# Second attention and experts of a two-layer kernel: rotation from PSUM, sums copied by banks, stores on another queue, five result places, block-wise waits

**Profile.** The page is one execution under the profiler, slowest core; times in us unless marked ns, Lnnn a source line. Parts: engine busy times, 40 slices in busy tenths (PEclk is TensorE's granted clock), DMA queues, the critical chain, the costliest instruction groups (busy, mean ns, idle before and its releaser), DMA issues.

```text
span 3420.0 us, 55954 instructions; the slowest of 8 cores (3367.7 to 3420.0 us)
## 1 busy us (share of the span) xinstructions
PE 3025.7 (88%) x22044; PEld 1933.3 (57%) x22044; DVE 841.2 (25%) x1267; ACT 1048.7 (31%) x1496; POOL 841.7 (25%) x945
## 2 busy tenths in 40 slices
PE   7997569999999999968777777875999999999997
PEld 4543256766856766733334444543776776776774
DVE  5417610201201111106663322222111110111110
ACT  5325512211212122114544555751212212212211
POOL 0004431212322222114444223123122222122120
PEclk9999779999999999988997888987999999999999
DMA  8347378999999999971103100125989999999992
GB/s 180 54 79 192 105 116 143 146 157 161 150 156 161 156 161 155 153 142 29 31 24 72 63 32 32 48 52 112 173 132 162 153 159 163 160 154 160 158 164 36
DMA packets 136698, 413.50 MB, mean 121 GB/s; under 512 B 33664, under 2 KB 34048, under 8 KB 135760
## 3 DMA queue, kind: packets, MB, share of 16 engines
q0 software_dynamic: 105232, 355.06, 62.2%
q1 hardware_dynamic: 31200, 54.73, 5.9%
HBM read 634.29 MB, written 67.83 MB: 205 GB/s over the span
## 4 chain that ended last, share of the span: by engine, by line
PE 79%; DVE 7%; DMA 4%; issue 4%; ACT 3%; POOL 1%; another core or an unknown queue 1%; DVEq 0%; SPq 0%; ACTq 0%; POOLq 0%
PE P L1127 37%; PE P L1096 18%; PE P L1577 4%; PE P L1530 4%; DMA xspill<-pf 3%; PE P L1552 2%; PE P L1608 2%; PE P L591 2%; PE P L560 2%; PE P L615 2%; PE P L679 1%; DVE pbf L1853 1%; PE P L1538 1%; PE P L1144 1%
## 5 line engine op out<-in xcount | busy, mean ns | idle before, releaser
L1127 PE MATMUL P<-pbf 128*128 128x280 bf16 x10752 | 1293.2, 284 | 9.6 <-ACTq L83 8.2
L1127 PEld LDWEIGHTS P<-pbf 128*128 128x128 bf16 x10752 | 1054.2, 98 | 247.3 <-issue 14.0
L1096 PE MATMUL P<-pbf,pf 128*128 128x512 bf16 (+1 forms) x3520 | 705.0, 380 | 17.5 <-DVE pf L1212 17.5
L1212 DVE SCALAR_TENSOR_TENSOR pf<-P,b_sb,pf 128x560 bf16<-128x560 f32 x352 | 281.7, 800 | 1756.1 <-ACT pf L1189 1737.1
L1189 ACT ACTIVATE pf<-P,b_sb 128x560 f32<-128x560 f32 x352 | 255.8, 727 | 1039.4 <-PE P L1127 1002.6
L1096 PEld LDWEIGHTS P<-pbf,pf 128*128 128x128 bf16 (+1 forms) x3520 | 302.0, 99 | 406.3 <-issue 71.3
L979 POOL DMA_DIRECT2D pbf<-W x528 | 295.1, 778 | 411.5 <-PE P L1127 365.5
L1775 ACT ACTIVATE pbf<-P 128x1024 bf16<-128x1024 f32 (+1 forms) x320 | 274.4, 897 | 147.1 <-PE P L1552 79.8
L1168 ACT ACTIVATE pf<-P,pf 128x1024 f32<-128x1024 f32 x64 | 71.3, 1113 | 562.8 <-PE P L1096 478.1
L1577 PE MATMUL P<-pf,pbf 128*128 128x129 bf16 x2176 | 200.6, 238 | 30.6 <-DVE pf L1945 30.6
L998 POOL DMA_INDIRECT pbf<-nspill,pf x80 | 76.7, 959 | 488.6 <-DMA pf<-slots 431.7
(11 more groups left out here) (231 smaller groups left out, 2176.3 us busy)
## 6 DMA issues: line engine op xcount, KB each, us to landing
pbf<-W POOLq DMA_DIRECT2D x496, 512.0 KB, 29.2
pf<-xspill SPq DMA_DIRECT2D x32, 512.0 KB, 3.7
pbf<-x SPq DMA_DIRECT2D x16, 512.0 KB, 5.4
pf<-x SPq DMA_DIRECT2D x16, 512.0 KB, 10.6
pbf<-W POOLq DMA_DIRECT2D x32, 256.0 KB, 30.6
y<-pf POOLq DMA_DIRECT2D x16, 512.0 KB, 4.2
xspill<-pf SPq DMA_DIRECT2D x12, 512.0 KB
nspill<-pf SPq DMA_DIRECT2D x16, 256.0 KB
```

The lines of the kernel that those rows point to most:

```text
L1096: m = e.matmul(bank[lo:lo + rows, h * 512:h * 512 + 512], self.hT[0:k, hk * CAP + tt * 128:hk * CAP + tt * 128 + rows], w3[0:k, h * 512:h ...
L1127: m = e.matmul(bank[:, h * 512:h * 512 + CAP // 2], self.ring[slot][:, w * 1024 + dk * 128:w * 1024 + dk * 128 + 128], self.xT[:, dk * CAP ...
L1212: e.scalar_tensor_tensor(self.hT[0:rows, hk * CAP:(hk + 1) * CAP].rearrange("p (h t) -> p h t", h=2), bank[0:rows], self.b12_sb[0:rows, c: ...
```

**Timings so far.**

| | before |
|---|---|
| median of 3 runs | 3415.7 us |
| the profiled execution: its time, the span of its slowest core | 3421.71 us, 3420.0 us |
| spans of cores 0 to 3, and 4 to 7 | 3389.5 to 3420.0, 3367.7 to 3376.9 us |
| TensorE busy in the span | 3025.7 us (88%) |
| 1650 to 1700 us (projections): busy PE, DVE, ACT, POOL; clock | 39.98, 31.64, 26.27, 19.80 us; 0.90 |
| 1850 to 2250 us (attention), in stretches of 50 us: TensorE busy; clock | 31.82 to 46.35 us; 0.73 to 1.00 |
| the two stages of experts: TensorE's granted clock; DMA share | 0.98 and 0.99; 0.94 and 0.89 |
| TensorE's wait for the second tile, turned at 1537.8 us | 7.18 us |

**Task.**

```python
x = x + attn_a(layernorm(x))     # linear attention, softmax over q's columns and k's rows, own layernorm
x = x + ffn(layernorm(x))        # 8 experts, each row goes to its top 2
x = x + attn_b(layernorm(x))
x = x + ffn(layernorm(x))

def attn_b(x):                   # T = 2048, D = 1024, 16 heads of 64, in two halves of 8
    q, k = (x @ Wq.T).reshape(B, T, 2, 8, 64), (x @ Wk.T).reshape(B, T, 2, 8, 64)
    v = (x @ Wv.T).reshape(B, T, 8, 128)
    q, k = rotary(rms_norm(q)), rotary(rms_norm(k))
    y1 = causal_attn(q[:, :, 0], k[:, :, 0], v)
    y2 = causal_attn(q[:, :, 1], k[:, :, 1], v)
    return (y1 - lam * y2).reshape(B, T, D) @ Wproj.T

def ffn(x):
    gate = softmax(top2(x @ Wr + br))              # zero for the other 6 experts
    for e in range(8):
        h = (x @ W1[e] + b1[e]) * silu(x @ W2[e] + b2[e])     # 2730 hidden
        out = out + gate[..., e:e + 1] * (h @ W3[e] + b3[e])
```

**Change tried.** In the second attention VectorE rotates k and q before the square, and multiplies q in the same tile; TensorE turns the next tile's rows after the q product; ScalarE's order follows, and the tables are loaded after the third tile's rows. The eight sums of a unit are ordered by rows (j, a), so that a bank closes with a key tile of the diagonal; each bank is copied by itself, with a semaphore of its own, into one of two places. Late tasks are spread over steps 5 to the end of a query block. The rows of y and of the normed copy are stored by SP instead of GpSimd. The experts have five result places instead of three, and the first result tile waits for hT block by block. In the first attention GpSimd's addition of beta stays at most two tiles ahead of VectorE. One early weight unit of the second experts (unit 6) is loaded later.

```diff
     def r_buffers(self):
-        self.R = [Route(self.pbf[:, k * 2048:(k + 1) * 2048].bitcast(F32)) for k in (21, 7)]
+        second = self.pbf[:, 6 * 2048:8 * 2048].bitcast(F32)
+        self.R = [Route(self.pbf[:, 21 * 2048:22 * 2048].bitcast(F32)), Route(second[:, 8 * VDE:2048])]
+        self.ev2 = second[:, 0:8 * VDE]
...
                 e.wait_ge(s("a_mmm"), 16)
-            elif t >= X1:
+            if t >= 2:
+                e.wait_ge(s("a_x1"), t - 1)
+            if t >= X1:
                 e.wait_ge(s(f"xa{(t - X1) % 2}"), 16 * ((t - X1) // 2 + 1))
...
         rows = 128 if tt < NST - 1 else TAIL
-        if tt == 0:
-            e.wait_ge(s("f_hev"), NHK * (n + 1))
         if tt >= 3:
...
                 w3, k = self.w3r, REM + 3
+            if tt == 0:
+                e.wait_ge(s("f_hev"), NHK * n + hk + 1)
             if tt == 0 and hk % 2 == 0:
...
         k = n * NST + tt
-        y, bank, gate = self.ys[k % 3], self.P[tt % 3], self.tab[n % 2][:, tt * 4 + 2:tt * 4 + 3].bitcast(F32)
+        y, bank, gate = self.ys[tt], self.P[tt % 3], self.tab[n % 2][:, tt * 4 + 2:tt * 4 + 3].bitcast(F32)
         e.wait_ge(s("f_ymm"), k + 1)
...
             e.wait_ge(s(f"f_tab{n % 2}"), 48 * (n // 2 + 1))
-        if k >= 3:
-            e.wait_ge(s(f"f_sc{(k - 3) % NST}"), 16 * ((k - 3) // NST + 1))
+        if n > 0:
+            e.wait_ge(s(f"f_sc{tt}"), 16 * n)
         if tt < NST - 1:
...
-        k, stride = (hp * 2 + m_) * (4 * qt + 4) + kt, qt + 1
-        if qt == 0 or k % stride or k // stride >= 32:
+        n = 8 * (4 * qt + 4)
+        k, at = (hp * 2 + m_) * (4 * qt + 4) + kt, [5 + p * (n - 6) // 31 for p in range(32)]
+        if qt == 0 or k not in at:
             return None
-        p = k // stride
+        p = at.index(k)
         return ((qt - 1) * 4 + p // 7, p % 7) if p < 28 else (qt * 4 - 1, p - 21)
...
             e.dma_start(out=self.b_x[t % 3][:], in_=dt["xspill"][t * 128:(t + 1) * 128, :]).then_inc(s(f"b_x{t % 3}"), 16)
-            if t == 0:
+            if t == 2:
                 e.dma_start(out=self.ctab.rearrange("p (t c) -> p t c", t=NLC),
...
         e.wait_ge(s("b_xn"), NLC)
+        for t in range(2):
+            self.b_reload(e, t)
         for t in range(NLC):
-            if t >= 2:
-                e.wait_ge(s("b_oe"), 2 * (t - 1))
-            e.dma_start(out=self.b_x[t % 2][:], in_=dt["xspill"][t * 128:(t + 1) * 128, :]).then_inc(s(f"b_r{t % 2}"), 16)
+            e.wait_ge(s("b_oe"), 2 * t + 2)
+            e.dma_start(out=dt["y"][t * 128:(t + 1) * 128, :], in_=self.b_x2[t % 2][:]).then_inc(s(f"xw{t % 2}"), 16)
+            if t + 2 < NLC:
+                self.b_reload(e, t + 2)
+            e.wait_ge(s("b_xn2"), t + 1)
+            e.dma_start(out=dt["nspill"][t * 128:(t + 1) * 128, :], in_=self.b_xnb[t % 2][:]).then_inc(s(f"nsp{t % 2}"), 16)
+
+    def b_reload(self, e, t):
+        e.dma_start(out=self.b_x[t % 2][:], in_=self.dt["xspill"][t * 128:(t + 1) * 128, :],
+                    ).then_inc(self.s(f"b_r{t % 2}"), 16)
...
-        e.tensor_tensor(yb, ev.rearrange("p (a j) c -> p a j c", a=2), y1.rearrange("p (a j) c -> p a j c", a=2),
+        e.tensor_tensor(yb, ev.rearrange("p (j a) c -> p a j c", a=2), y1.rearrange("p (j a) c -> p a j c", a=2),
                         ALU.add).then_inc(s("b_nrm"), 1)
-
-    def b_pool_y(self, e, n):
...
-    def b_pool_xn(self, e, n):
...
         e.wait_ge(s("b_exp"), sg + 1)
-        if kt == 0 and u > 0:
-            e.wait_ge(s("b_acc"), u)
-        for a in range(2):
-            for j in range(j0, 4):
-                m = e.matmul(self.acc(a * 4 + j), self.E[sg % 4][:, a * 512 + j * 128:a * 512 + j * 128 + 128],
-                             self.vx[:, (kt * 8 + hp * 2 + a) * VDE:(kt * 8 + hp * 2 + a + 1) * VDE],
-                             start=(kt == 0 and (a * 4 + j) % 3 == 0), stop=(kt == 4 * qt + j), skip_group_check=True)
+        for k in range(2 * j0, 8):
+            j, a = divmod(k, 2)
+            if kt == 0 and u > 0 and k % 3 == 0:
+                e.wait_ge(s(f"b_ac{k // 3}"), u)
+            m = e.matmul(self.acc(k), self.E[sg % 4][:, a * 512 + j * 128:a * 512 + j * 128 + 128],
+                         self.vx[:, (kt * 8 + hp * 2 + a) * VDE:(kt * 8 + hp * 2 + a + 1) * VDE],
+                         start=(kt == 0 and k % 3 == 0), stop=(kt == 4 * qt + j), skip_group_check=True)
         m.then_inc(s("b_pv"), 1)
...
         for t in range(NLC):
-            if t + 1 < NLC:
-                e.wait_ge(s("b_xn"), t + 2)
-                e.wait_ge(s("b_xTe"), t + 1)
-                self.b_turn(e, turn_x, self.b_xn[(t + 1) % 2]).then_inc(s("b_xTm"), 1)
             e.wait_ge(s("b_xTe"), t + 1)
...
             if t >= 1:
-                e.wait_ge(s("b_kab"), t)
+                e.wait_ge(s("b_sqk"), t)
             self.b_project(e, t, P[0], self.wkT).then_inc(s("b_kmm"), 1)
...
             if t >= 1:
-                e.wait_ge(s("b_qab"), t)
+                e.wait_ge(s("b_sqq"), t)
             self.b_project(e, t, P[1], self.wqT).then_inc(s("b_qmm"), 1)
...
                 self.b_tensor_q(e, turn_qk, t - 1)
+            if t + 1 < NLC:
+                e.wait_ge(s("b_xn"), t + 2)
+                self.b_turn(e, turn_x, self.b_xn[(t + 1) % 2]).then_inc(s("b_xTm"), 1)
             if t == 0:
...
         e.activation(self.lams[:, 2:4], self.lams[:, 0:2], AF.Exp).then_inc(s("b_lamexp"), 1)
         self.b_scalar_norm(a, 0)
-        self.b_scalar_norm(a, 1)
         e.wait_ge(s("b_xTm"), 1)
         e.activation(self.b_xnT[0][:], turn_x, AF.Copy).then_inc(s("b_xTe"), 1)
+        self.b_scalar_norm(a, 1)
         for t in range(NLC):
             b = t % 2
-            if t + 1 < NLC:
-                e.wait_ge(s("b_xTm"), t + 2)
-                e.activation(self.b_xnT[(t + 1) % 2][:], turn_x, AF.Copy).then_inc(s("b_xTe"), 1)
-            e.wait_ge(s("b_kmm"), t + 1)
+            if t >= 1:
+                e.wait_ge(s("b_kTm"), t)
+                self.b_scalar_turned(e, t - 1, self.kT, turn_qk).then_inc(s("b_kTe"), 1)
+            e.wait_ge(s("b_kab"), t + 1)
             if t >= 1:
                 e.wait_ge(s("b_ssq"), t)
             e.activation(self.sq[:], P[0][:], AF.Square).then_inc(s("b_sqk"), 1)
             if t >= 1:
-                e.wait_ge(s("b_kTm"), t)
-                self.b_scalar_turned(e, t - 1, self.kT, turn_qk).then_inc(s("b_kTe"), 1)
-            e.wait_ge(s("b_qmm"), t + 1)
+                e.wait_ge(s("b_qTm"), t)
+                self.b_scalar_turned(e, t - 1, self.qT, turn_qk).then_inc(s("b_qTe"), 1)
             e.wait_ge(s("b_ssk"), t + 1)
-            e.activation(self.sq[:], P[1][:], AF.Square).then_inc(s("b_sqq"), 1)
             if t >= 2:
                 e.wait_ge(s("b_kh"), t - 1)
             self.b_scalar_r(a, self.ssk[b], self.rk[b]).then_inc(s("b_rk"), 1)
-            if t >= 1:
-                e.wait_ge(s("b_qTm"), t)
-                self.b_scalar_turned(e, t - 1, self.qT, turn_qk).then_inc(s("b_qTe"), 1)
-            if t + 2 < NLC:
-                self.b_scalar_norm(a, t + 2)
-            e.wait_ge(s("b_ssq"), t + 1)
-            if t >= 2:
-                e.wait_ge(s("b_qh"), t - 1)
-            self.b_scalar_r(a, self.ssq[b], self.rq[b]).then_inc(s("b_rq"), 1)
+            if t + 1 < NLC:
+                e.wait_ge(s("b_xTm"), t + 2)
+                if t >= 1:
+                    e.wait_ge(s("b_vmm"), t)
+                e.activation(self.b_xnT[(t + 1) % 2][:], turn_x, AF.Copy).then_inc(s("b_xTe"), 1)
+            e.wait_ge(s("b_qab"), t + 1)
+            e.activation(self.sq[:], P[1][:], AF.Square).then_inc(s("b_sqq"), 1)
             e.wait_ge(s("b_vmm"), t + 1)
             if t == 0:
...
             e.activation(self.vx.rearrange("p (t h c) -> p t h c", t=NLC, h=8)[:, t, :, 0:128],
                          P[2].rearrange("p (h c) -> p h c", h=8), AF.Copy).then_inc(s("b_ve"), 1)
+            e.wait_ge(s("b_ssq"), t + 1)
+            if t >= 2:
+                e.wait_ge(s("b_qh"), t - 1)
+            self.b_scalar_r(a, self.ssq[b], self.rq[b]).then_inc(s("b_rq"), 1)
+            if t + 2 < NLC:
+                self.b_scalar_norm(a, t + 2)
         e.wait_ge(s("b_kTm"), NLC)
         self.b_scalar_turned(e, NLC - 1, self.kT, turn_qk).then_inc(s("b_kTe"), 1)
...
         for t in range(NLC):
             b = t % 2
-            e.wait_ge(s("b_sqk"), t + 1)
+            e.wait_ge(s("b_kmm"), t + 1)
             if t >= 1:
                 e.wait_ge(s("b_kh"), t)
             self.b_vector_rotate(e, P[0], t, self.ak, self.bk).then_inc(s("b_kab"), 1)
+            if t + 2 < NLC:
+                self.b_vector_norm(v, t + 2)
+            e.wait_ge(s("b_sqk"), t + 1)
             if t >= 2:
                 e.wait_ge(s("b_rk"), t - 1)
             e.reduce_sum(self.ssk[b][:], self.sq.rearrange("p (g d) -> p g d", d=HD), axis=AX.X).then_inc(s("b_ssk"), 1)
-            if t >= 1:
-                self.b_vector_q(e, t - 1)
```

(75 more changed lines are left out.)

**After the run.** The edit saved 4.7% of the run time.

The kernel after took 3259.12 us (median of 4 runs, 3248.26 to 3267.76). The ratio to the kernel before, runs beside runs, is 0.953 with a 95% interval of 0.947 to 0.959: about 160 us less. In some executions of the kernel before and of four of the experiments one die ran at a lower clock, and the kernel took up to 15% longer; these are left out everywhere.

A forecast was written before the change was run, and what follows sets the result against it. The prediction took TensorE to bound the kernel, with its idle time in the second attention. Its terms, 62 + 6 + 69 + 10 = 147 us, were taken as 135 for hidden waits, so 3281 us, range 3235 to 3335.

The forecast's parts named there:

- Projections: Second attention's projections: q has a whole tile before TensorE asks for it; a tile falls from 17.08 to about 13.2 us, sixteen save 62.
- The rival: Projections: VectorE's in-order loop stands still for square, eviction and root, stretching a tile to about 20 us; 3460 us, chance 0.02.
- Start: Start of the second attention: the second tile's rows no longer queue behind the tables; 6 us of a 7.2 us wait.
- Copies of the sums: Second attention: copies by bank begin while the last key tiles still run; 27 of 30.6 us waited for the sums go.
- Late tasks: Second attention: later, evenly spread tasks take 22 of the 23.9 us that TensorE waited for GpSimd.
- Exponentials: Second attention: of 49.9 us that TensorE waited for exponentials, 5 were counted as saved.
- Clock: Second attention: fewer gaps also raise TensorE's clock, 0.73 to 0.93 in most stretches; an estimate of 15 us.
- The whole of the scores: Second attention after the projections: copies, GpSimd waits, exponentials and clock together save 69 us.
- the stores on SP: Rows stored by SP instead of GpSimd: counted as saving nothing.
- Experts: Experts: waiting block by block takes most of TensorE's 17.5 us for the last hidden blocks; 10 counted, with weights streaming at 0.9 of the DMA.
- hidden waits: Whole kernel: the terms' sum of 147 us was taken as 135 to allow for waits not seen.
- held-back GpSimd adds of the first attention: First attention: GpSimd's held-back adds were counted as saving nothing.

**Why the prediction was right, and where its terms were off.**

The forecast was faster, by 135 us: 3281 us, in 3235 to 3335. Measured were 3259.12 us, a ratio of 0.953 and 157 us less between the medians. The main cause is the second attention, where most of TensorE's waits ended and its matmuls then ran at a higher clock: from its first projection to its first score it takes 203.6 us instead of 276.0, and from the first score to the last 389 us on one die and 403 on the other instead of 454 and 468. These two, with 7 us at the start, are about 145 of the 162 us that the stages' medians sum to; the experts give the other 17. Over the whole kernel the same 22044 matmuls kept TensorE busy for 50 us less (2975.6 instead of 3025.7 us, slowest core of each profile), so of the 173 us between these two spans (3420.0 and 3246.7) 123 are idle time that is gone and 50 are matmuls that run faster.

- *Projections, 62 us expected (a tile from 17.08 to 13.2).* The mechanism was right: q has a whole tile before TensorE asks for it, the 3.63 us wait is gone and with it the lower clock behind it. The new order of the projections alone, put into the kernel before, brought the stage to 202.7 us. The size was 10 us too small. The 13.2 added 2.4 us of standing still to VectorE's busy time of before, 10.8 us a tile, which held a multiply of q of 2.52 us. The standing still was right (2.45 us in the tile after); the busy time was not, it fell to 9.75. The 2.52 us were not the multiply's own time: GpSimd's add ran beside it, and the new order puts the multiply where GpSimd is idle, at 1.23 us. With a GpSimd operation put back there the multiply took 2.67 us, the tile 13.6 and the stage 226.9 us. The same run shows that VectorE's loop is now what a tile lasts: 1.4 us more in one of its operations are 1.4 us more a tile. It is so only just, since TensorE is busy for 11.86 of a tile's 12.20 us; the 12.5 us that the forecast gave its three projections and turns were too many. The rival that this loop would stretch the tile past 17.08, to about 20 us, was right about the loop and wrong about its length. Its price, 3460 us, was also not worked out in full: 16 tiles at 20 us cost 47 us, and the forecast's other terms, 85 us, would have outweighed them.
- *Start, 6 us expected, as the second tile's rows no longer queue behind the tables.* From the experts to the first projection 70.0 us instead of 77.4, and 71.9 with the new order of the projections alone. That part moves the tables and also the place where ScalarE takes up the second tile; which of the two ended the wait was not run.
- *Copies of the sums, 27 us expected of the 30.6 that TensorE waited for them.* With the sums copied bank by bank and nothing else changed the scores took 34 to 35 us less; the wait ended, and the clock in the scores rose with it (0.86 to 0.90 on the cores before, 0.91 with it).
- *Late tasks, 22 us expected of the 23.9 that TensorE waited for GpSimd.* With the tasks moved and nothing else changed the scores took 18 and 24 us less on the two dies, but the way behind them 6 us more; in the whole change that way is no longer than before (80.4 us for 81.7), and which part prevents it was not run. The step that was off: one of the four waits, 7.0 us, is a turn behind the last score, where nothing is left to be put in front; 6.4 us of it remain.
- *Exponentials, 5 us of 49.9 expected.* 45.7 us are left, so the size was right, and the trace shows what keeps most of them: the norm of a finished row is a late task in ScalarE's own order, and the exponentials behind it wait until VectorE has its statistics. TensorE's waits right behind the 12 norms that fall among the scores sum to about 27 us. The longest of them (after, core 5):

```profile
1782.99 0.21 DVE L1824 BATCH_NORM_AGGREGATE pf<-pf 128x2 f32<-128x12 f32 x1
1783.30 0.29 ACT L1814 ACTIVATE pf<-pf,epst 128x1 f32<-128x1 f32 x1 [5.24 <-DVE pf L1824]
...
1783.83 1.94 ACT L1774 ACTIVATE pbf<-P 128x1024 bf16<-128x1024 f32 x2
...
1784.99 0.61 PE L1549 MATMUL P<-pbf 64*128 64x512 bf16 x2 [4.20 <-ACT pbf L1774]
```

- *Clock, 15 us expected of the fewer gaps.* It rose to 0.92 to 0.94 in the scores. What that gave can be read from TensorE's busy time between the first and the last score, for nearly the same matmuls (core 2 before, then core 5 after, each on the die with the longer scores; length, then busy us of PE, PEld, DVE, ACT, POOL, then clock):

```profile
1816.40:2284.10 467.70, 366.50 (x3551) 222.81 (x3551) 135.15 (x273) 279.30 (x346) 130.91 (x96) 0.86 0.17 47
...
1716.50:2120.70 404.20, 349.87 (x3553) 215.26 (x3553) 136.28 (x304) 276.25 (x346) 109.10 (x63) 0.92 0.20 54
```

So 17 of the 64 us are faster matmuls, and 12 of 63 on a pair of cores of the dies with the shorter scores (core 5 before, core 2 after): the 15 were about right. No run raises the clock with the waits left as they are, so that the clock rose because the gaps went is not shown by itself. The whole of the scores, 69 us expected with it, gave 64 to 65: the longer die (cores 0 to 3 before, 4 to 7 after) went from 468 to 403 us, the shorter from 454 to 389. The copies and the late tasks alone add up to 53 and 58; the 7 to 11 us over these are about what this stage moves from run to run, and the stores on SP, forecast at nothing, were not run alone.

- *Experts, 10 us expected.* They gave 9.0 and 7.6 us in the two stages, and 7.4 and 7.7 with only the five result places and the waits block by block. The forecast had the streaming weights take some of the 17.5 us back; 15 to 17 of them went.
- *12 us held back for hidden waits.* No such wait showed: the terms summed to 147 us and the stages to 162.
- *Nothing from the held-back GpSimd adds of the first attention.* The experts' first matmul comes at 453.2 us after and 453.3 before, so nothing it was.

**What to carry to other kernels.**

Look at what comes just before a wait as well as at the wait: when an engine asks for a result one tile later, both its idle time and the lower clock behind it go. When operations are put in a new order, don't carry their durations over from the old profile without looking at what ran beside them on the other engines: here one multiply was 2.52 us in one place and 1.23 in another. A mean can hide this: look at the shortest of a group beside it. And take a row of total waits apart by where its cases lie, since one of four may be out of the change's reach.

**What the hardware showed.**

VectorE's multiply of q, with two inputs in SBUF, does not get done while a GpSimd operation that began before it reads and writes SBUF. It took 1.21 to 1.23 us alone and 2.52 to 2.88 beside GpSimd, and it ended 1.07 to 1.09 us after GpSimd's operation in every such tile: before the change, and after it with a GpSimd operation put beside the multiply again (there GpSimd began at 1639.18 us and took 1.89, VectorE began at 1639.63 and took 2.52, so it ended 1.08 us behind). GpSimd's add for k, which had begun first, did not grow (2.35 us with the multiply beside it, 2.36 without). It goes the other way round too: GpSimd's multiply of k, which in the kernel before began about 0.55 us before VectorE's multiply ended, took 2.32 us there in the median and 1.90 after the change. VectorE's rotations, with one input in PSUM, took 1.21 to 1.23 us with and without GpSimd beside them. The Trainium skill states this in "SBUF — State Buffer", section "Who interferes with whom": a VectorE instruction with two SBUF inputs contends with a GpSimd instruction that reads SBUF, the lock between them is exclusive, and the order of issue decides who blocks. This case's traces agree, with the 1.07 to 1.09 us and the 2.32 us above.

TensorE's granted clock also showed how a short wait costs twice. Before the change (core 2) TensorE waited 3.63 us in each tile; then the clock stood at 0.50, the lower of its two levels (1.2 of 2.4 GHz), from the turn's start at 1669.8 us to 1673, and the turn and the projection behind it took longer, about 1.01 and 4.8 us in tile after tile. Where the wait was 2.32 us (core 7 of the kernel before with GpSimd's add held back), the turn ran at the full clock in 0.61 us; the projection behind it ran so too in most tiles, 3.62 us, and in 6 of 15 the clock fell to 0.50 within it, 5.30 us:

```profile
1669.86 1.01 PE L1538 MATMUL P<-ident_sb,pbf 128*128 128x128 bf16 x8 [3.63 <-DVE pbf L1853]
1670.67 4.84 PE L1530 MATMUL P<-pbf 128*128 128x512 bf16 x16
...
1690.30 0.61 PE L1539 MATMUL P<-ident_sb,pbf 128*128 128x128 bf16 x8 [2.32 <-DVE pbf L1854]
1690.74 5.30 PE L1531 MATMUL P<-pbf 128*128 128x512 bf16 x16
```

After the change, with no wait over 0.34 us in a tile, the clock was 1.00 from 1600 to 1650 us, amid the projections (core 5).
